# Placeholder fills on ScalarE, a shared first norm, and finer set-up stages in an adaLN transformer block

### Which function is being tuned?

```python
mod = (_silu(c) @ wmod).reshape(B, 6, 1, -1)
sa, ca, ga, sb, cb, gb = (mod[:, i] for i in range(6))
ga = (2 * (ga >= 0) - 1) * jnp.maximum(jnp.abs(ga), 0.25)      # gb likewise
h = _layernorm(x) * (1 + ca) + sa
x = x + ga * attn(h)        # 16 heads of 16, causal softmax, biases on qkv and proj
h = _layernorm(x) * (1 + cb) + sb
x = x + gb * ffn(h)         # silu(gate) * up, down
# in ffn each x @ w.T is of fp4-quantised operands (blocks of 16, scale = max / 6)
```

### Which lines change?

- The fills of `kst`'s first half (1.0) and of `qst` (0.0) move from GpSimd's start to two ScalarE activations behind the tanh. The fill of `kst`'s second half (`late_places`) stays on GpSimd.
- Of the first norm's four tiles ScalarE makes two and VectorE two.
- The split of w_attn is two stages: q and k (`split_attn`), then v (`split_v`), which VectorE's order has behind the first hT.
- The modulation's rows are `mod_rows` (one product) and four stages `rows_more` (three products, and the bias product); the order has scores and a `qk` between them.
- The order of all stages on all engines is found anew. In it four `warm` stages stand behind the first two transposes, where before one stood ahead of them and three behind them; the other seven stay near the end.

```diff
-WARM_STAGES, WARM_PRODUCTS = 11, 4
+WARM_STAGES, WARM_PRODUCTS, HEAD_WARM = 11, 4, 4
 ORDER (the beginnings)
     "pe": (
-        "kTTkkkqqVVrqmssqsssTsrvTrvssvvoqssqVssvrvssvsvsVssvrvssvvswwsvsswvrssvqssvqssvvwssTwvssvssssTvvvw"
+        "TTkkkkqqVVmMqrMMssMqssTosvsvTrvsvsqssqVsvsrsvsvvsVsswvswvrssvwvswssvsrvssvssvqqssvsvssvwssvsTsTw"
     "act": (
-        "nTTqqVrVnvqvvssqsssTsrTbssvsyqsbVssqrssssbyVssvvrssbysswssrwwssbqssyqssnswbsvssssvwsTsTwrsswbsVs"
+        "nTTqqVVrnvvvqssqsssTsrTbssvyqssbqssrVssbsyVsswsvwbrsssvyssswrbsswssynsssqssbqswssTsTwswbrsvvssqy"
     "dve": (
-        "amiTTqqaMrqrqcTTOWcyWqcrqWcrWywcwraWqwcyqWnwwcyTrTwwWcnyqWqwwawwrptwplxFXqtqQlxgrguTusXTggoyuyQu"
+        "aNmiTTIqqarqMOqcTrTWcqWqcrWcywWryrcawwwyWyncqWwqcTTwWwrcqnWyqwwrawwpwtFlxqXpqtQlgTugrxTugsyXoyug"
 ...
 GpSimd, at the start
             places = Chain(pool, places_set, 0)
-            places.add(nc.gpsimd.memset(kst[:, :, :, 0:HALF].bitcast(F32), 1.0)).done()
-            places.add(nc.gpsimd.memset(qst[:, :, :, :].bitcast(F32), 0.0)).done()
 ScalarE, behind the tanh
+            act.wait_ge(consts_made, IDENT)
+            for dst, value in ((kst[:, :, :, 0:HALF], 1.0), (qst[:, :, :, :], 0.0)):
+                dst = dst.rearrange("p g m q -> p (g m) q")
+                nc.scalar.activation(dst, ident[:, 0:1].unsqueeze(2).to_broadcast([P, NG * NM, HALF]), ACT.Copy,
+                                     scale=0.0, bias=value).then_inc(places_cleared, 1)
 ...
             def ln1(n, hf):
-                for t in range(HT):
+                for t in range(HT if i else HT - SHARED):
 ...
 VectorE
-            def split_attn(n):
+            def split_pieces(first, end):
                 dve.wait_ge(loaded["wattn"], 16)
-                for i, (raw, hi, lo) in enumerate(attn_pieces()):
+                for i, (raw, hi, lo) in list(enumerate(attn_pieces()))[first:end]:
                     nc.vector.tensor_copy(hi, raw).then_inc(attn_hi, 1)
                     dve.wait_ge(attn_hi, i + 1)
                     nc.vector.tensor_tensor(lo, raw, hi.bitcast(F32), ALU.subtract).then_inc(attn_lo, 1)
+            def split_attn(n):
+                split_pieces(0, CC)
+            def split_v(n):
+                split_pieces(CC, 2 * CC)
+            def ln1_shared_(n, hf):
+                dve.wait_ge(ln1_rstd, 2)
+                for t in range(HT - SHARED, HT):
+                    tile = x_norm[:, t, :]
+                    nc.vector.tensor_scalar(tile, tile, rstd[:, t:t + 1], offset[:, t:t + 1], ALU.mult, ALU.add
+                                            ).then_inc(ln1_shared, 1)
 ...
 TensorE
             def mod_rows(n):
                 pe.wait_ge(loaded["mod_rows"], 16)
                 wait_bank(pe, read, 0, free=("mod_rows",))
-                for k in range(MODS - 2):
-                    for cc in range(CC):
...
+                mod_products(0)
+            def rows_more(n, j):
+                if j < MODS - 3:
+                    mod_products(j + 1)
+                    return
                 pe.wait_ge(bias_made, 2)
                 pe.wait_ge(loaded["wproj"], 16)
                 for cc in range(CC):
...
```

More of the change, by code:

```diff
@@ L59 @@
     "pe": (
[L60 to L64, removed]
@@ L65 @@
-        "ddhhkd"),
+        "TTkkkkqqVVmMqrMMssMqssTosvsvTrvsvsqssqVsvsrsvsvvsVsswvswvrssvwvswssvsrvssvssvqqssvsvssvwssvsTsTw"
+        "svrwvsvqssvVssVsvvsswqwssvvsswwwssvvrsspssvvpssqqssvvvssvTxssvgssvugTrssvvugssugVssvvssuxssvvssh"
+        "Vssvrvsshgqvvssdhssvvrssvvhugpqssdssvrvssuguqvvsspgqssvvrssuhxssvvhgussvvrssvvgdussvvvssrhhgssvv"
+        "vdssvvvssugrssvvvussvvvsshxpvvvrsshgussvvvssgudhhrssvvvgdussvvvssguhhvvvssxrpssvvgugussvvdhssvvv"
+        "sshgrudvvvssguhssvvvssxpssvvvhgrugussvvdhssvvvhssgvvssuguxvvvdhhgugukpkdhkhgugudhhxdguguhhckgugu"
@@ L66 @@
+        "kkhhddhhkd"),
     "act": (
-        "nTTqqVrVnvqvvssqsssTsrTbssvsyqsbVssqrssssbyVssvvrssbysswssrwwssbqssyqssnswbsvssssvwsTsTwrsswbsVs"
-        "yVqssbssqwsswsswwssrwssnsylsssxqssqssXlssTssggvrxssTysgsassgssssvXssVssharVhsygvqssssshrssshgyqv"
-        "slsgsxrssssyaqsgqvsrssXhssylvsshgrasysgsssshxhvragssyssssgrssyXsssshhagvryssssgssrlhhsaygsssgxss"
-        "hshsXarsgsygsslahhssssrgxsysgsshsaXshgssrglsysxssahsshsgsgyXahhggahhlggxhhXagghahgghahhh"),
+        "nTTqqVVrnvvvqssqsssTsrTbssvyqssbqssrVssbsyVsswsvwbrsssvyssswrbsswssynsssqssbqswssTsTwswbrsvvssqy"
@@ L71 @@
+        "ssVsbVssqwsswsswwsswrssnsslssyqqxssssXsslTgssgrsTsgyssxagVssssXssshsssraVsshygqssvssrhsvhysgvqss"
+        "lvssrvsxgvsqssagyssrqsshXsslygsshrasgyvsxsssshrhasgsyssssrvgssyssssXhyrashsgssgsshhlarysgsssxsgs"
+        "hsXshrassyggsslahssshsrgyxsgshsssXsasshglrgssyhsxsahssgssgyXahhggahhlggxhhXagghhagghhahh"),
     "dve": (
-        "amiTTqqaMrqrqcTTOWcyWqcrqWcrWywcwraWqwcyqWnwwcyTrTwwWcnyqWqwwawwrptwplxFXqtqQlxgrguTusXTggoyuyQu"
-        "srhhognyqrudhnhgptqldxgXruyusqropqygtuQhslhguorgudxrshhoyygXdnuygnrQusrhhoguyptgusdhhlrogydxugXu"
@@ L74 @@
-        "shhQnrpyogtuguslxdhhorXdygungusyhoQpthgnrugulxdsXohhguygusydQohhnuusptohdhluxuXDdsQedouusouusoHf"
-        "dddR"),
+        "aNmiTTIqqarqMOqcTrTWcqWqcrWcywWryrcawwwyWyncqWwqcTTwWwrcqnWyqwwrawwpwtFlxqXpqtQlgTugrxTugsyXoyug"
+        "uQrnhsohgyqhdrnhuygptrqlxduXgsuqoprgtquyhQsrlguhoxgdyurshyhnoXdgrugnusyQprhtyoguhgusdrhhlgodxyuX"
+        "guhsnhQoprgtugusyldhxhyogndurXghusQopthygugluxrdshXonhgyugusQdhyhounusptodhhluxuXDdsQedouusouufs"
+        "oHdddR"),
     "pool": (
-        "natnssssssssssssssssssssssssssssnssspsssssssssssssssssssnsesesslssssdsxslssssssssesdssxossshssss"
@@ L78 @@
-        "sssohssssssrslsssrsdsxesossshslssssssosssshssdosrxssssrssspshsssosewsshslssrsosshsssrdxssesosssh"
-        "lssrsssossdsrhxesohslssdssrossshsssxroheolhrrohohrrr"),
+        "natnssssssssssssssssssssssssnssssssssssssssssssssssspsssnessslessssssdsxsslssssdsxssssossshsssss"
+        "sohssssssesrslsssssrdxsseoshsssslsssssssoshpsrsdsssxorsssssshessswossshlsssosrssrshssdxssesohlss"
+        "rsosssssshrdsxsessoslshssssrdsoxssshroheolhrrohohrrr"),
     "sp": (
-        "ooLssssrssrssSyowersaryssysersensyssoerydsllrslsysresyrssseyesreysstlersyersryrsasyeeytsrlnyerry"
@@ L82 @@
-        "yetlreerytleyedryeyteltftt"),
+        "ooLsssrssSssrsoysrysrsereywsyrssessaeosyeslnrslsryeysesdsryreslysssrtlsrysryrasseeyeeytlrsyenrry"
+        "yetlryeedertlyeryeytelfttt"),
 }
@@ L233, in make_plan @@
     for i in range(WARM_STAGES):
-        add('pe', 0, 'warm', (i,))
+        add('pe', 0, 'warm', (i,), [] if i < HEAD_WARM else [('pe', B - 1, 'values', NSEG - 1, NG - 1,
+            last_block(NSEG - 1))])
     add('sp', 0, 'load_x', (0,))
@@ L239, in make_plan @@
     add('dve', 0, 'split_attn', (), [('sp', 0, 'load_x', 0)])
+    add('dve', 0, 'split_v', (), [('dve', 0, 'split_attn')])
+    add('dve', 0, 'ln1', (0,), [('pool', 0, 'ln1_stats', 0)])
     def front(b, hf):
@@ L245, in front @@
         add('dve', b, 'ln1_stats', (hf,), [('sp', b, 'load_x', hf)] + know(last_front('pool', 'ln1_stats', b, hf)))
-        add('pool', b, 'ln1_stats', (hf,), [('dve', b, 'ln1_stats', hf)] + know(last_front('act', 'ln1', b, hf)))
+        add('pool', b, 'ln1_stats', (hf,), [('dve', b, 'ln1_stats', hf)] + know(last_front('act', 'ln1', b, hf), last_front('dve', 'ln1', b, hf)))
         add('act', b, 'ln1', (hf,), [('pool', b, 'ln1_stats', hf)])
@@ L250, in front @@
         for cc in range(CC):
-            add('pe', b, 'h_T', (cc, hf), [('act', b, 'ln1', hf)] + know(*ago), bank_until=('act', b, 'h_T', cc, hf))
+            add('pe', b, 'h_T', (cc, hf), [('act', b, 'ln1', hf), ('dve', b, 'ln1', hf)] + know(*ago), bank_until=('act', b, 'h_T', cc, hf))
             add('act', b, 'h_T', (cc, hf), [('pe', b, 'h_T', cc, hf), ('dve', 0, 'mod_cols')] + know(*ago,
@@ L269, in front @@
             p = hf * 2 + i
-            add('pe', b, 'v', (p,), [('dve', b, 'h_T', cc, hf) for cc in range(CC)] + [('dve', 0, 'split_attn')],
+            add('pe', b, 'v', (p,), [('dve', b, 'h_T', cc, hf) for cc in range(CC)] + [('dve', 0, 'split_v')],
                 bank_until=('act', b, 'v', p))
@@ L305, in weights_prepared @@
         add('sp', 0, 'late_loads', (), [('sp', 0, 'load_x', 1)])
-        add('sp', 0, 'load_down', (), [('dve', 0, 'split_attn'), ('sp', 0, 'late_loads')])
+        add('sp', 0, 'load_down', (), [('dve', 0, 'split_v'), ('sp', 0, 'late_loads')])
         add('pe', 0, 'mod_rows', (), [('dve', 0, 'mod_cols'), ('pe', 0, 'qk', 0, 0, 0), ('sp', 0, 'late_loads')],
             bank_until=('dve', 0, 'mod_rows'))
-        add('dve', 0, 'mod_rows', (), [('pe', 0, 'mod_rows'), ('dve', 0, 'qk', 0, 0, 0)])
+        for j in range(MODS - 2):
+            add('pe', 0, 'rows_more', (j,), [('pe', 0, 'mod_rows')])
+        add('dve', 0, 'mod_rows', (), [('pe', 0, 'rows_more', MODS - 3), ('dve', 0, 'qk', 0, 0, 0)])
         add('pe', 0, 'rows_T', (), [('dve', 0, 'mod_rows')], bank_until=('dve', 0, 'rows_T'))
@@ L341, in attention @@
                     number = UNITS_TO[s] + r
```

(50 more changed lines are left out.)

### Where does the old version spend its time?

The page is one execution under the profiler, slowest core; times in us unless marked ns, Lnnn a source line. Parts: engine busy times, 40 slices in busy tenths (PEclk is TensorE's granted clock), DMA queues, the critical chain, the costliest instruction groups (busy, mean ns, idle before and its releaser), DMA issues.

```text
span 361.7 us, 8026 instructions; the slowest of 8 cores (355.6 to 361.7 us)
## 1 busy us (share of the span) xinstructions
PE 338.3 (94%) x2713; PEld 238.7 (66%) x2713; DVE 257.0 (71%) x530; ACT 251.3 (69%) x387; POOL 205.4 (57%) x325
## 2 busy tenths in 40 slices
PE   7989897898989999999999999999999999998893
PEld 6878454343646366576766776877777768986872
DVE  6852587577785876565778786779886997888470
ACT  1526897799999998966768797685795775443320
POOL 8801354323017464764697587988739938772630
PEclk9896999699999999999999999999999999999999
DMA  6975728622636222141532504101002100200002
GB/s 161 274 194 113 161 53 231 126 44 74 160 79 177 60 45 59 29 90 38 132 89 58 127 13 117 42 3 47 25 7 59 24 10 7 63 3 29 2 1 69
DMA packets 27575, 27.97 MB, mean 77 GB/s; under 512 B 8678, under 2 KB 19588, under 8 KB 27524
## 3 DMA queue, kind: packets, MB, share of 16 engines
q1 hardware_dynamic: 27524, 27.36, 31.4%
HBM read 10.30 MB, written 2.11 MB: 34 GB/s over the span
## 4 chain that ended last, share of the span: by engine, by line
PE 40%; DVE 8%; issue 3%; POOL 3%; ACT 2%; DVEq 0%; POOLq 0%; ACTq 0%
PE psW L1812 19%; PE psY L1875 9%; PE psS L1855 7%; PE psW L1887 2%; PE psW L1925 2%; DVE by_blocks L867 1%; DVE arena L872 1%; POOL arena L1196 1%; DVE arena L882 1%; POOL arena L1194 1%; DVE by_blocks L871 1%; DVE dn_gated L1649 1%; PE psW L1896 1%; ACT prob L1313 1%; PE psS L1734 0%
## 5 line engine op out<-in xcount | busy, mean ns | idle before, releaser
L1313 ACT ACTIVATE prob<-psS 128x1024 f32<-128x1024 f32 (+2 forms) x160 | 143.9, 941 | 30.3 <-PE psS L1855 24.2
L1130 POOL TENSOR_SCALAR_AFFINE_SELECT prob<-prob 128x128 f32<-128x128 f32 (+1 forms) x176 | 62.4, 383 | 75.7 <-ACT prob L1313 75.1
L1875 PE MATMUL psY<-prob,v_ones 128*17 128x256 f32 (+1 forms) x960 | 76.9, 432 | 3.9 <-ACT y_raw L1321 2.8
L1812 PE MATMUL psW<-wgu,xqT 128*128 128x352 f32 x384 | 70.7, 331 | 0.9 <-DVE dn_gated L1649 0.7
L1812 PEld LDWEIGHTS psW<-wgu,xqT 128*128 128x128 f32 x384 | 60.8, 188 | 7.0 <-issue 4.9
L1855 PE MATMUL psS<-qst,kst 64*128 64x256 f32 (+1 forms) x480 | 61.6, 355 | 2.6 <-ACT prob L1313 2.3
L1855 PEld LDWEIGHTS psS<-qst,kst 64*128 64x128 f32 x480 | 35.9, 189 | 36.0 <-issue 18.8
L1875 PEld LDWEIGHTS psY<-prob,v_ones 128*17 128x17 f32 x960 | 20.9, 96 | 38.9 <-issue 18.9
L1812 PE MATMUL psW<-hT,wqkv 128*128 128x512 f32 x96 | 27.2, 422 | 2.0 <-DVE hT L1522 1.8
L872 DVE SCALAR_TENSOR_TENSOR arena<-arena,by_blocks 128x704 f32<-128x704 f32 (+1 forms) x30 | 27.1, 903 | 1.0
L1196 POOL TENSOR_TENSOR arena<-arena,h_scales 128x64 f32<-128x64 f32 (+1 forms) x30 | 26.5, 883 | 2.4
(11 more groups left out here) (152 smaller groups left out, 524.8 us busy)
## 6 DMA issues: line engine op xcount, KB each, us to landing
kst<-parts_k SPq DMA_DIRECT2D x48, 128.0 KB, 2.5
qst<-parts_q SPq DMA_DIRECT2D x48, 128.0 KB, 2.5
x_norm<-x SPq DMA_DIRECT2D x4, 512.0 KB, 6.2
x_res<-x SPq DMA_DIRECT2D x8, 256.0 KB, 2.9
out<-x_res SPq DMA_DIRECT2D x8, 256.0 KB, 2.2
y_all<-y_raw SPq DMA_DIRECT2D x48, 32.0 KB, 2.0
y_all<-w_mod SPq DMA_DIRECT2D x1, 1024.0 KB, 14.1
rows<-mod_dram SPq DMA_DIRECT2D x4, 256.0 KB, 3.9
```

The costliest lines, as they stand in the source:

```text
L1130: ins = nc.gpsimd.affine_select(out=tile, in_=tile, compare_op=ALU.is_ge, fill=0.0, base=0, pattern=[[0, places], [1, P]], channel_multipl ...
L1313: nc.scalar.activation(weights(n, sg, g, kb, r), score_banks(n, sg, g, kb, r), ACT.Exp, scale=D ** -0.5).then_inc(exped, 1)
L1812: last = nc.tensor.matmul(out_ap, *((a, w) if weight_moves else (w, a)), start=(i == 0), stop=(i == len(todo) - 1))
L1875: last = nc.tensor.matmul(psY[j * M:j * M + D + 1, off:off + w], v_ones[:, kb, g * GH + j, :], weights(n, sg, g, kb, r)[:, t, i * w:(i + 1 ...
```

### What were the times without the change?

| | before |
|---|---|
| time, median of 3 | 363.67 us |
| the profiled execution's own time | 363.56 us |
| span of its slowest core (2) | 361.7 us |
| spans of the 8 cores | 355.6 to 361.7 us |
| granted clock, mean, core 2 | 0.975 |
| TensorE busy | 338.3 us (94%) |
| VectorE busy | 257.0 us (71%) |
| ScalarE busy | 251.3 us (69%) |
| GpSimd busy | 205.4 us (57%) |

### What was expected?

The prediction took TensorE, busy 94% of the span, to bound the kernel. An earlier start (1 us), less idle and half-speed time from the pieces (1 us) and the other order (0.3 us) gave 363.7 - 2.3 = 361.4 us, range 358.5 to 365.0.

### Faster or slower?

The kernel now needs 1.5% less time.

| | before | after |
|---|---|---|
| time, median of 4 | 364.01 us | 359.07 us (357.55 to 360.16) |
| ratio | 1 | 0.9851, 95% interval 0.9812 to 0.9891 |
| the profiled execution's own time | 363.56 us | 360.16 us |
| span of its slowest core (2 in both) | 361.7 us | 358.3 us |
| spans of the 8 cores | 355.6 to 361.7 us | 350.6 to 358.3 us |

The change saves 4.9 us by the medians, and 1.5% by the ratio. Medians are taken over all runs and ratios over fast runs alone, without those in which one die ran at a lower clock, so a ratio can differ a little from the quotient of two medians. On the slowest core TensorE's busy time is the same to 0.2 us. In the mean of the eight cores the span fell from 358.1 to 354.2 us: TensorE's busy time fell by 1.7 us (336.9 to 335.3), its idle time by 2.2 us (21.1 to 18.9). Time at half speed counts as busy.

What follows compares the result with a forecast made beforehand.

Steps and rivals of the forecast that it cites:

- Only TensorE's idle time, its filler and its half-speed stretches count: Whole kernel: TensorE is busy 94% of the span, so only its idle time, filler or half-speed stretches can shrink.
- The start of the first product is worth 1 us: First product, at 19.86 us before: shared norm and moved fills start it 0.5 to 1.9 us sooner, counted as 1 us.
- the casts escape the fill: VectorE's casts before hT: if GpSimd's remaining fill doesn't catch them, the first product starts 1.9 us sooner, otherwise 0.5.
- 17.0 + 0.4 + 0.7 + 1.3: End of hT if GpSimd's fill, starting about 0.4 us sooner, catches the second cast: about 19.3 us.
- Four warm stages take 4.9 us and end near 18: TensorE's filler between transposes and first product: 32 records take 4.9 us, against 3.71 us for 24, until about 18.
- The pieces let the first scores start near 30.5 us: Modulation's rows partly behind the first scores: these start near 30.5 us, not 32.83, and ScalarE's exponentials with them; 1 us.
- The new order is worth 0.3 us: The other order of the stages: counted as a gain of 0.3 us.
- TensorE's wait near 60 us: Stall at 64.32 us before, 2.84 us idle on ScalarE's read of y; the new order might lengthen such stalls.
- The rival, more stalls in the new order, 366.5 us: One more stall like the one at 64.32 us, with the clock halved behind it, gives 366.5 us; chance of slower 0.13.

Runs made afterwards that it cites:

- Two kernels with the same beginning: The changed kernel with the order of before from 38 us on (ratio 0.9922), and that kernel with two loads behind the y transfers (0.9956).
- the last fill later: The changed kernel, but GpSimd's fill of kst's second half stands behind the second norm's statistics: 359.32 us against 364.33, ratio 0.9859.

### Why the kernel gained 1.5% where 0.6% was forecast

The main cause of the gain is two parts of about equal size. The products that make the modulation's rows, cut in pieces with other products between them, gave 1.9 us when they were put into the old kernel alone (ratio 0.9949, interval 0.9903 to 0.9995) and 2.6 us when they were taken out of the changed one (0.9922 against 0.9851). The order found anew from 38 us on gave 2.6 us (0.9922 with the old one, 0.9851 with the new). The head's code (two fills on ScalarE, the shared norm, the split of v later, four filler stages) gave nothing alone (0.9997). Added to the head's code alone, each of the two parts gives 0.9922, 2.7 us. Each of these differences is known to 0.5 or 0.6%, about 2 us; their sum is the measured 4.9 us within that.

The forecast was 361.4 us, with 358.5 to 365.0; measured were 359.07 us. The sum behind it had three terms: 1 us for an earlier start, 1 us for the pieces and 0.3 us for the new order. The runs give nothing, about 2.3 and 2.6 us. That the time lies inside the range is due to the width of the range: one term was too large and two too small. Point by point:

- *Only TensorE's idle time, its filler and its half-speed stretches count.* This held. On the slowest core TensorE's busy time was 338.3 us before and 338.1 us after; in the mean of the cores its idle time fell by 2.2 us and its busy time, in which the half-speed stretches are, by 1.7 us.
- *The start of the first product is worth 1 us: GpSimd's remaining fill catches the second cast of w_attn, and hT, the input of that product, comes at 19.3 us (0.5 us gained, 1.9 if the casts escape the fill).* The fill did catch the cast: it took 3.35 us beside the fill and ended 0.28 us behind it, and it took 0.42 us when the fill was moved away. The Trainium skill, in "SBUF — State Buffer", section "Who interferes with whom", says that VectorE and GpSimd share a port pair as an exclusive lock, that copies and casts can take it, and that the other engine blocks for a whole instruction. The trace agrees for this cast, which started 0.44 us behind the fill; the subtraction between the casts took 0.69 us with the fill there or not. But the 1 us in the sum didn't come. (The terms given for hT, 17.0 + 0.4 + 0.7 + 1.3, add up to 19.4.) On core 2 hT was ready at 19.80 us and the first product started at 19.95, against 19.86 before. There x landed 0.4 us later in this execution (7.30 us against 6.90), and the modulation's columns, behind VectorE's two tiles of 1.02 us, came at 12.26 us against 11.12. The missing gain isn't an accident of that core: in the mean of the cores the first product started at 19.8 us against 19.9. With the fill moved away, so that the casts escaped it, the start came 0.8 us sooner and not 1.9, since the filler then held TensorE on all eight cores.
- *Four warm stages take 4.9 us and end near 18.* On core 2 they took 3.74 us and ended at 17.35, and much the same on core 0. On the other six cores they took 4.5 to 5.2 us, near the estimate, and ended between 17.6 and 20.5. The 3.71 us for three stages, from which 4.9 was worked out, had been read in a stretch with a granted clock of 0.63 and 0.80; a duration is only to be scaled together with its clock.
- *The pieces let the first scores start near 30.5 us, and with the half-speed stretches behind it this is worth 1 us.* The mechanism was right and its size too small. The first scores started at 32.18 us on core 2, 0.65 us sooner than before, and in the mean of the cores at 30.9 us, 2.0 us sooner; the pieces are worth 1.9 to 2.7 us. Most of that can be found in the clock. In the three kernels with the rows in a block the granted clock between 25 and 45 us was 0.82, 0.84 and 0.85 in the mean of the cores; in the five with pieces it was 0.88, 0.90, 0.91, 0.95 and 0.96. Twenty microseconds times the difference of the two means, 0.92 - 0.84, is 1.7 us at full speed; counted from 20 us on, where some cores have such a stretch too, it is 1.6 us. On core 2 of the kernel before the clock fell to half near 30 us, some 3 us into a block of 2-column products that ran for 4.2 us in one go; in pieces they run for 1.84 us at a time, with 512-column products between. The pieces don't do away with the fall: with the block all 24 cores of three profiles have a half-speed stretch between 25 and 45 us, with pieces 24 of the 40 cores of five, among them all eight of the old kernel with the pieces alone. Two kernels with the same beginning differ by 0.05 (0.90 and 0.95), so the size is rough, and what in the block brings the fall on was not measured.
- *The new order is worth 0.3 us.* This is the step that failed most: it was worth 2.6 us. Between 45 and 135 us TensorE was idle 5.1 to 6.2 us in the five kernels with the old later order and 2.9 to 3.2 us in the three with the new one. A part of it is TensorE's wait near 60 us for ScalarE to read y, the attention's sums, up to 2.8 us and 1.3 us in the mean of the cores before, which the forecast had seen and taken as a danger and not as something to win. No single cause of it was found: with the load of w_down and the first load of gate rows moved behind two y transfers, in the kernel with the old later order, the wait shrank to 0.8 to 1.6 us, another came at 72 us on six cores, and the ratio was 0.9956 against 0.9922. The waits aren't all gone with the new order: five of its cores wait 0.9 to 2.1 us for ScalarE's exponentials near 76 to 80 us, and between 135 and 270 us TensorE is idle 1.9 to 2.2 us in the three kernels with the new order, against 0.8 to 0.9 us in the five with the old. So the idle time accounts for about 1.6 us of the 2.6. What stays open is which of the moved stages the gain hangs on.
- *The rival, more stalls in the new order, 366.5 us.* It didn't happen here, as the new stalls are smaller than those that went. There are traces of it: the waits near 80 us, and between 300 and 330 us a granted clock of 0.96 in the mean of the cores (0.94 on core 2), against 1.00 before.

### What carries over to other kernels?

A wait that a timeline shows inside a stretch whose order is about to be redone is a term of the forecast, on the side of the gain as well as of the loss. In this kernel many small products in one go cost more than their own duration, by the half-speed stretch that came with them on every core, and spreading them between large ones paid 1.9 to 2.7 us. Taking two fills of three from the way of VectorE gained nothing while the third still started just ahead of the operation that all wait for, and with the third out of the way the filler was the next bound. And one core is a poor witness: the slowest core showed the first scores 0.65 us sooner where the mean of the cores showed 2.0.

### What did the runs show of the hardware?

- A VectorE cast of 128x512 took 0.42 us alone and 3.35 us when GpSimd's fill of 3.51 us had started 0.44 or 0.45 us ahead of it, both in the changed kernel and in the one with the head's code alone; a subtraction of the same size took 0.69 us in either case.
- ScalarE fills 128x4096 in 3.60 us from a broadcast column, and GpSimd fills it in 3.51: here the fills changed engine at a price of 0.09 us each.
- 32 records of warm products took 3.74 us on core 2 of the changed kernel, with a granted clock of 1.00 between 12 and 20 us, and 4.99 us on core 1 of the one with the last fill later, with 0.79, and this decides whether filler bounds the start.
- A block of 32 products of 2 columns (3.6 to 4.8 us) came with a half-speed stretch between 25 and 45 us on 24 of 24 cores; two pieces of 16 (1.84 us each) and 512-column products between, on 24 of 40.
- The eight cores of one execution differ in where their half-speed stretches lie: between 25 and 45 us the granted clock of the kernel before was 0.66 on core 0, 0.82 or 0.83 on six others and 0.91 on core 7.
